# Attention outputs normalised with queries on partitions instead of after a DMA move

## The chip, the cores and the metric

The kernel runs on one core of one Trainium2 chip. The metric is the device time of one execution in microseconds (us); before the change it was 5859.38 us, the median of 3 runs between 5856.24 and 5863.28. One separate execution was profiled, and everything read from the trace comes from that one.

## The reference

Sixteen sequences of 512 tokens with 256 features go through four blocks, each followed by a layer norm of the block's output added to its input. Block 1 is a state-space model (SSM) and a GELU MLP; block 2 is causal attention with 16 heads of 16 features and a mixture of 8 experts with 2 chosen per token; block 3 is full attention, 16 heads again, with low-rank additions to its four weights; block 4 is an MLP with a sine term. Both attentions are cut here to what the change touches:

```
scores = einsum('bhqd,bhkd->bhqk', q, k) / sqrt(16)      # causal mask in block 2 only
probs  = softmax(scores, axis=-1)
attn   = einsum('bhqk,bhkd->bhqd', probs, v)
attn   = attn.transpose(0, 2, 1, 3).reshape(B, S, D) @ wo.T
```

The SSM is, for each of 16 states, a first-order scan over the 512 tokens of all 256 features, multiplied by a row of C and summed over the states.

## The kernel before

One loop runs over the sequences. While the two attention layers of sequence s run (layer 0 is block 2, layer 1 is block 3), the SSM of sequence s+1 runs beside them in small pieces; the sine MLP of sequence s-1 and the GELU MLP of s+1 follow. A tile has 128 partitions; 512 tokens are four such tiles. All order is written by hand: each engine has its own program, and engines wait for each other on counted semaphores.

A layer's attention is 17 slots. Slots i = 0 to 15 take head group i//4 (4 heads) and key tile i%4. In a slot PE makes the scores of two pairs of heads (L597), ACT takes their exponentials (L836), and PE multiplies those of the slot before by the values (`values(i - 1)`, L618) into one PSUM bank `ps_o`. Each head owns 32 rows there: 16 outputs and 16 copies of the softmax sum, since the values' tile `v_strip` holds a one beside each value. Scores must have their row maxima subtracted, so DVE reduces a first copy of the scores (`row_max`, L1114) 12 tiles ahead; after the eighth tile of a group DVE splits the maxima into three bf16 parts (`split_maxima`, L1122 to L1128), PE turns them (L586), ACT copies them (L823) and SP moves them into `qT`.

When a group's four slots are through, ACT copies `ps_o` into `pv` (L851). SP then moves the 16 output rows of each head to `attnT` (a view of `fT`) and the 16 sum rows to `sums` (`zt`) by one DMA of 128 KB each, L435 and L436 in `move_pv`. DVE inverts all sums, 256 columns at a time, and multiplies (`divide(half)`, L1136 and L1138; a half is two groups). `divide(0)` stands in DVE's program at the end of slot 13, `divide(1)` behind slot 16. PE multiplies the two halves by the output weight (`add_rows`, L503), and DVE adds that to the residual (`base`, L1070). In layer 1 PE's program has two pieces of the next sequence's GELU MLP between: `gelu_in` (8 transposes, L479) before the first half and `gelu_first` (L486) between the halves.

Every second slot does one SSM step: PE spreads a row of B and one of C over partitions (L546), ACT makes `decay` (L762) and copies C's row (L767), DVE makes `drive` (L995) and scans (L1007), POOL multiplies by C (`cs`, L1394) and adds up (`acc`, L1398). In layer 1, at slot 13 the SSM's result is taken over, and at slots 15 and 16 DVE adds up and normalises it for the GELU MLP (L1042, L1049, L1014, L1059).

PSUM tiles of two banks come from three units, `UNITS[k % 3]`, which the tiles of a layer take in turn: scores for the maxima (emptied by DVE), scores for the exponentials (by ACT), and the turned maxima (by ACT). PE waits for a unit until its previous tile has been emptied.

## Time and profile before

| | us |
|---|---|
| median of 3 runs | 5859.38 |
| profiled execution, its own time | 5870.97 |
| its span, first to last instruction | 5869.2 |
| PE busy | 4248.6 (72%) |
| DVE busy | 3972.2 (68%) |
| ACT busy | 2260.2 (39%) |
| POOL busy | 1690.2 (29%) |
| DVE L1136, 128 reciprocals of 128x256 | 223.4 |
| DVE idle before L1136, waiting for the DMA of `zt` | 35.2 |
| 256 DMAs `pv` to `fT` and `zt`, each | 2.8 to landing |

Busy time counts an engine's own instructions; shares are of the span. No engine is busy throughout, so what a change is worth is read stage by stage. The mean TensorE clock that was granted is 0.837 of full speed. One sequence takes about 357 us. The rows below follow one attention layer 1 (sequence 10, 4012 to 4096 us) and the layer 0 of the next sequence (4192 to 4276 us).

### The profile page before, as it was taken

How to read it: one execution, taken by the hardware profiler on the slowest of the kernel's cores; microseconds unless marked ns; L12 is line 12 of the kernel's file. 1: busy time of each engine (PE TensorE's matmuls, PEld its weight loads, DVE VectorE, ACT ScalarE, POOL GpSimd, SP SyncE). 2: the span in 40 equal slices, each digit the busy share in tenths (PEclk: the TensorE clock that was granted, in tenths of full speed). 3: DMA queues.
4: the chain of work that ended last, by engine and by line, in shares of the span. 5: the costliest groups of instructions: out<-in, count | busy, mean ns of one | idle time of the engine just before them, and what ended most of it. 6: DMA issues, size and time to landing. Idle time of an engine off the chain costs nothing. (4 is left out here: it accounts for less than half of the span.)

```text
span 5869.2 us, 65117 instructions
## 1 busy us (share of the span) xinstructions
PE 4248.6 (72%) x18192; PEld 2047.7 (35%) x18192; DVE 3972.2 (68%) x6552; ACT 2260.2 (39%) x3269; POOL 1690.2 (29%) x1275
## 2 busy tenths in 40 slices
PE   2577777777777777777777777777777776777877
PEld 0233324333243433324333243332434333243332
DVE  5576676767767576775766767677675767757655
ACT  2234434243443434433344342434424344332423
POOL 5342331323323142330423313233231423303200
PEclk9888778797887988888787897878979888887988
DMA  2110111101111101111101111011111111111011
GB/s 66 36 31 21 44 39 44 38 12 44 44 40 39 33 28 37 44 38 39 44 12 44 41 42 38 12 44 44 42 37 31 29 38 44 38 39 44 8 44 44
DMA packets 117068, 216.77 MB, mean 37 GB/s; under 512 B 15600, under 2 KB 87216, under 8 KB 104128
## 3 DMA queue, kind: packets, MB, share of 16 engines
q1 hardware_dynamic: 116672, 212.02, 12.9%
q8 instruction: 184, 3.01, 0.2%
q14 instruction: 212, 1.74, 0.1%
HBM read 118.11 MB, written 58.72 MB: 30 GB/s over the span
## 5 line engine op out<-in xcount | busy, mean ns | idle before, releaser
L1114 DVE TENSOR_REDUCE mx<-ps_u 128x2 f32<-128x1024 f32 (+3 forms) x1024 | 1004.9, 1017 | 305.9 <-PE ps_u L578 150.9
L836 ACT ACTIVATE wide<-ps_u 128x1024 f32<-128x1024 f32 (+3 forms) x1024 | 851.0, 863 | 595.1 <-PE ps_u L597 322.9
L1394 POOL TENSOR_TENSOR cs<-state,c_row 128x512 f32<-128x512 f32 x480 | 755.9, 1575 | 985.0 <-ACT c_row L767 811.6
L575 PE MATMUL ps_u<-qkT 96*128 96x512 bf16 (+3 forms) x2048 | 720.7, 436 | 306.8 <-DMA qkT<-scratch 234.6
L1007 DVE TENSOR_TENSOR_SCAN state<-decay,drive 128x512 f32<-128x512 f32 x512 | 673.0, 1345 | 133.9 <-POOL cs L1394 110.5
L1398 POOL TENSOR_TENSOR acc<-acc,cs 128x512 f32<-128x512 f32 x480 | 700.8, 1460 | 70.2 <-POOL cs L1394 64.4
L597 PE MATMUL ps_u<-qkT 99*128 99x512 bf16 (+3 forms) x2048 | 642.5, 395 | 89.1 <-DMA qkT<-m_rows 72.8
L618 PE MATMUL ps_o<-wide,v_strip 128*32 128x512 f32 (+3 forms) x4096 | 506.6, 570 | 20.8 <-ACT wide L836 10.5
L1373 POOL TENSOR_SCALAR ve<-mv 128x4 f32<-128x4 f32 x80 | 18.8, 235 | 1648.3 <-DVE mv L1018 1648.3
L575 PEld LDWEIGHTS ps_u<-qkT 96*128 96x128 bf16 x2048 | 208.4, 114 | 707.0 <-issue 299.3
L546 PE MATMUL ps_b<-bc_parts,pick 96*128 96x512 bf16 x512 | 230.2, 450 | 253.7 <-DVE drive L995 194.9
L705 PE MATMUL ps_u<-w_exp,fT 128*128 128x512 f32 x832 | 397.6, 631 | 0.0
L823 ACT ACTIVATE m_rows<-ps_u 12x512 bf16<-12x512 f32 x128 | 74.7, 584 | 808.1 <-PE ps_u L586 808.1
L762 ACT ACTIVATE decay<-ssm_xn,a_neg 128x512 f32<-128x512 f32 x512 | 344.0, 714 | 63.2 <-DVE state L1007 62.2
L503 PE MATMUL ps_u<-w_down,wide 128*128 128x256 f32 x1024 | 268.7, 409 | 112.2 <-DVE wide L1182 112.2
L995 DVE TENSOR_TENSOR drive<-dx,ps_b 128x512 f32<-128x512 f32 x512 | 326.3, 678 | 30.3 <-PE ps_b L546 29.0
L767 ACT ACTIVATE c_row<-ps_b 128x512 f32<-128x512 f32 x256 | 153.4, 599 | 496.0 <-PE ps_b L546 496.0
L597 PEld LDWEIGHTS ps_u<-qkT 99*128 99x128 bf16 x2048 | 210.7, 109 | 331.3 <-issue 145.6
L1272 DVE SCALAR_TENSOR_TENSOR base<-ps_u,combine,base 128x256 f32<-128x256 f32 x416 | 201.3, 484 | 126.6 <-PE ps_u L705 115.2
L503 PEld LDWEIGHTS ps_u<-w_down,wide 128*128 128x128 f32 x1024 | 199.0, 200 | 218.0 <-DVE wide L1182 163.3
L1136 DVE RECIPROCAL zt<-zt 128x256 f32<-128x256 f32 x128 | 223.4, 1745 | 35.2 <-DMA zt<-pv 35.2
L479 PE MATMUL ps_u<-ident,xn 128*128 128x128 f32 x512 | 98.3, 355 | 203.1 <-DVE xn L1032 110.0
(197 smaller groups left out, 6534.5 us busy)
## 6 DMA issues: line engine op xcount, KB each, us to landing
qkT<-scratch SPq DMA_DIRECT2D x384, 256.0 KB, 5.0
scratch<-wide SPq DMA_DIRECT2D x128, 384.0 KB, 4.6
fT<-pv SPq DMA_DIRECT2D x128, 128.0 KB, 2.8
zt<-pv SPq DMA_DIRECT2D x128, 128.0 KB, 2.8
x_tok<-in_x SPq DMA_DIRECT2D x16, 512.0 KB, 3.6
out<-base SPq DMA_DIRECT2D x16, 512.0 KB, 3.0
qkT<-m_rows SPq DMA_DIRECT2D x384, 4.0 KB
w_exp<-in_w_exp SPq DMA_DIRECT2D x1, 2048.0 KB
```

The lines of the kernel that those rows point to most:

```text
L503: mm = pe.matmul(bank[:, t // 2, t % 2 * D:(t % 2 + 1) * D], src[:, k, t * P:(t + 1) * P], w[:, k, :], start=(k == 0 and t % 2 == 0), stop ...
L575: mm = pe.matmul(bank[:, j, 0:n], qT[0:KQK, h, qt * P:(qt + 1) * P], kT[0:KQK, h, 0:n], start=True, stop=bool(l))
L597: mm = pe.matmul(bank[:, j, 0:L - q0], kT[0:KQK + MROWS, h, kt * P:(kt + 1) * P], qT[0:KQK + MROWS, h, q0:L], start=True, stop=bool(l))
L618: mm = pe.matmul(bank[j * STRIP:(j + 1) * STRIP, q0:L], v_strip[:, kt, h * STRIP:(h + 1) * STRIP], prob[i % 2][:, j // 2, j % 2, 0:L - q0] ...
L705: mm = pe.matmul(bank[:], fT[:, k, t * P:(t + 1) * P], w_exp[:, k, e2 * 2 * D:(e2 + 1) * 2 * D], start=(k == 0), stop=(k == KD - 1))
L762: act.activation(decay[half], dT[:, half, :], ACT.Exp, scale=a_neg[:, half, n:n + 1]).then_inc(decay_ready, 1)
L836: act.activation(prob[i % 2][:, u, :, 0:n], bank[:, :, 0:n], ACT.Exp, scale=QK_SCALE).then_inc(g.evac["main", "act"], 1)
L995: ins = dve.tensor_tensor(drive[half], dx[:, half, :], bank[:], ALU.mult)
L1007: dve.tensor_tensor_scan(state[half][:], decay[half], drive[half], 0.0, ALU.mult, ALU.add).then_inc(state_ready, 1)
L1114: dve.tensor_reduce(mx[:, qt, h:h + 2], bank[:, :, 0:n], AX.X, ALU.max).then_inc(g.evac["main", "dve"], 1)
L1394: pool.tensor_tensor(dst, state[half][:], c_row[n % 2][:], ALU.mult).then_inc(state_used, 1)
L1398: pool.tensor_tensor(acc[:, half, :], acc[:, half, :], cs[half][:], ALU.add).then_inc(y_ready, 1)
```

## The change

Instead of SP moving outputs and sums, PE transposes `pv` of each group (four 128x128 transposes, `outputs_over`) so that queries lie on partitions, into a two-bank unit `t` which takes a turn in the rotation. DVE there inverts one sum per head and query (128x16 elements) and multiplies the 256 outputs by it, straight from PSUM, into `o_tok` (`normalise_outputs`). Per half, four transposes (`outputs_back`) and one ACT copy (`outputs_in`) bring the result back to `attnT`. `v_strip` now holds each head's 16 values and then its 16 ones, where values and ones alternated.

```diff
@@ slot_uses
+                if i % T == 1 and i // T:
+                    names.append((f"t{l}_{i // T - 1}", "dve"))
+                if i == 2 * T + 2:
+                    names.append((f"a{l}_0", "act"))
@@ attn_uses
-                    + [(f"wo{l}", "dve", (0, 1), "sum")])
+                    + [(f"t{l}_{NG - 1}", "dve", UNITS[2], "main"), (f"a{l}_1", "act", UNITS[1], "a"),
+                       (f"wo{l}", "dve", UNITS[0], "sum")])
@@ v_heads
-            return v_strip[:, t, :].rearrange("p (h d c) -> p h d c", d=HD, c=2)[:, :, :, 0]
+            return v_strip[:, t, :].rearrange("p (h c d) -> p h c d", d=HD, c=2)[:, :, 0, :]
@@ SP
-            def move_pv(seq, l, gr):
-                g.wait_evac(sp, seq, f"o{l}_{gr}")
-                half, r0 = gr // 2, gr % 2 * GH * HD
-                sp.dma_start(attnT[r0:r0 + GH * HD, half, :], pv[gr % 2][0:P:2, :]).then_inc(pv_moved[gr], 16)
-                sp.dma_start(sums[r0:r0 + GH * HD, half, :], pv[gr % 2][1:P:2, :]).then_inc(pv_moved[gr], 16)
...
-                    for gr in range(NG):
-                        move_pv(seq, l, gr)
-                        if gr + 2 < NG:
-                            move_m(seq, l, gr + 2)
+                    for gr in range(2, NG):
+                        move_m(seq, l, gr)
@@ PE
+            def outputs_over(seq, l, gr):
+                bank = g.wait_free(pe, seq, f"t{l}_{gr}")
+                g.wait_evac(pe, seq, f"o{l}_{gr}")
+                for t in range(T):
+                    mm = pe.transpose(bank[:, 0, t * P:(t + 1) * P], pv[gr % 2][:, t * P:(t + 1) * P], ident[:])
+                mm.then_inc(g.filled["main"], 1)
+            def outputs_back(seq, l, half):
+                bank = g.wait_free(pe, seq, f"a{l}_{half}")
+                g.wait_evac(pe, seq, f"t{l}_{2 * half + 1}")
+                for t in range(T):
+                    mm = pe.transpose(bank[:, 0, t * P:(t + 1) * P], o_tok[:, t, :], ident[:])
+                mm.then_inc(g.filled["a"], 1)
@@ PE, attention slots
+                    if i % T == 1 and i // T:
+                        outputs_over(seq, l, i // T - 1)
                     if i:
                         values(i - 1)
                     if i % T == 2 and i // T + 1 < NG:
                         maxima_out(i // T + 1)
+                    if i == 2 * T + 2:
+                        outputs_back(seq, l, 0)
@@ ACT
+            def outputs_in(seq, l, half):
+                bank = g.wait_filled(act, seq, f"a{l}_{half}")
+                act.activation(attnT[:, half, :], bank[:, 0, :], ACT.Copy).then_inc(g.evac["a", "act"], 1)
...
-                        if gr >= 2:
-                            act.wait_ge(pv_moved[gr - 2], (seq * 2 + l + 1) * 2 * 16)
                         act.activation(pv[gr % 2][:], bank[:], ACT.Copy).then_inc(g.evac["main", "act"], 1)
...
+                    if i == 2 * T + 2:
+                        outputs_in(seq, l, 0)
@@ DVE
-                def divide(half):
-                    for gr in (2 * half, 2 * half + 1):
-                        dve.wait_ge(pv_moved[gr], (seq * 2 + l + 1) * 2 * 16)
-                    for part in range(2):
-                        own = slice(part * L // 2, (part + 1) * L // 2)
-                        step(dve.reciprocal(sums[:, half, own], sums[:, half, own]))
-                        step.wait()
-                        dve.tensor_tensor(attnT[:, half, own], attnT[:, half, own], sums[:, half, own],
-                                          ALU.mult).then_inc(attn_ready, 1)
+                def normalise_outputs(gr):
+                    bank = g.wait_filled(dve, seq, f"t{l}_{gr}")[:, 0, :].rearrange("p (t h c) -> p t h c", t=T, h=GH)
+                    step(dve.reciprocal(recip[:], bank[:, :, :, HD]))
+                    step.wait()
+                    own = o_tok[:, :, gr % 2 * GH * HD:(gr % 2 + 1) * GH * HD].rearrange("p t (h d) -> p t h d", d=HD)
+                    dve.tensor_tensor(own, bank[:, :, :, 0:HD], recip[:].unsqueeze(3).to_broadcast([P, T, GH, HD]),
+                                      ALU.mult).then_inc(g.evac["main", "dve"], 1)
...
-                    if i == NSLOT - 3:
-                        divide(0)
-                divide(1)
+                    if i % T == 1 and i // T:
+                        normalise_outputs(i // T - 1)
+                normalise_outputs(NG - 1)
```

PE's program at a layer's end is put in another order too, as the rows of it show. On DVE, in slots 9 and 10 of layer 1, before (`L1126` to `L1128` end the split of the last group's maxima, L1007 is the SSM's scan):

```order
L1126 CAST m_cols<-mrest 128x4x4
L68 REGISTER_ALU
L1128 TENSOR_TENSOR m_cols<-mrest,m_cols 128x4x4
L1001 REGISTER_ALU
L1003 REGISTER_ALU
L1007 SCALAR_TENSOR_TENSOR state<-decay,drive 128x512
```

and now, with the reciprocal and product of `normalise_outputs`:

```order
L1150 CAST m_cols<-mrest 128x4x4
L68 REGISTER_ALU
L1152 TENSOR_TENSOR m_cols<-mrest,m_cols 128x4x4
L98 REGISTER_ALU
L1157 RECIPROCAL recip<-ps_u 128x16
L68 REGISTER_ALU
L1160 TENSOR_TENSOR zt<-ps_u,recip 128x4x64
L1025 REGISTER_ALU
L1027 REGISTER_ALU
L1031 SCALAR_TENSOR_TENSOR state<-decay,drive 128x512
```

Two instructions now stand between the maxima and the scan of slot 10; the same pair stands at the ends of slots 5 and 13.

On PE, at the end of layer 1, before (L618 is the last `values`, L479 `gelu_in`, L503 the output weight, L486 `gelu_first`; a row with L689 or L68 is a wait):

```order
L618 MATMUL ps_o<-wide,v_strip 32x512 x4
L479 MATMUL ps_u<-ident,xn 128x128 x8
L68 REGISTER_ALU
L689 ISA
L503 MATMUL ps_u<-w1o,fT 128x256 x2
L689 REGISTER_ALU
L503 MATMUL ps_u<-w1o,fT 128x256 x2
L68 ISA
L68 REGISTER_ALU
L486 MATMUL ps_o<-decay,w_fc 128x512 x2
L689 ISA
L503 MATMUL ps_u<-w1o,fT 128x256 x2
```

and now (L499 the output weight, L568 `outputs_over`, L475 `gelu_in`, L576 `outputs_back`, L482 `gelu_first`):

```order
L630 MATMUL ps_o<-wide,v_strip 32x512 x4
L499 MATMUL ps_u<-w1o,fT 128x256 x4
L68 REGISTER_ALU
L568 MATMUL ps_u<-ident,pv 128x128 x4
L68 REGISTER_ALU
L475 MATMUL ps_u<-ident,xn 128x128 x8
L68 REGISTER_ALU
L576 MATMUL ps_u<-ident,zt 128x128 x4
L68 ISA
L482 MATMUL ps_o<-decay,w_fc 128x512 x2
L68 REGISTER_ALU
L499 MATMUL ps_u<-w1o,fT 128x256 x4
```

The first half of the output weight has moved ahead of `gelu_in`, eight transposes have joined, and the last half stands behind `outputs_back` and `gelu_first`. (A product in fp32 shows as two instructions in the trace, so L503 x4 here is x8 there.)

## Rows read from the trace of the kernel before

**Rows 1.** Windows of core 0: per engine busy us (instructions); granted clock, DMA share, GB/s.
```profile
4012.00:4058.00 46.00, 39.05 (x198) 10.37 (x196) 43.77 (x54) 34.56 (x44) 23.22 (x17) 0.96 0.04 13
...
4086.30:4095.10 8.80, 8.55 (x28) 6.38 (x28) 4.24 (x6) 3.25 (x4) 0.00 (x0) 0.72 0.02 6
...
4206.00:4248.00 42.00, 32.35 (x275) 15.41 (x274) 39.50 (x54) 27.07 (x45) 22.21 (x16) 0.94 0.08 27
...
4262.00:4274.50 12.50, 9.06 (x25) 5.19 (x25) 7.34 (x7) 1.19 (x2) 10.85 (x8) 0.50 0.06 22
```

**Rows 2.** Timeline of POOL, end of layer 1: start, us, operation, [idle before <-releaser].
```profile
4056.07 2.11 POOL L1394 TENSOR_TENSOR cs<-state,c_row 128x512 f32<-128x512 f32 x1 [2.04 <-DVE state L1007]
```

**Rows 3.** Timeline of DVE, end of layer 1 of the same sequence.
```profile
4069.49 1.42 DVE L1042 SCALAR_TENSOR_TENSOR acc<-hT,dp,acc 128x512 f32<-128x512 f32 x2 [6.39 <-POOL acc L1398]
...
4070.82 1.75 DVE L1136 RECIPROCAL zt<-zt 128x256 f32<-128x256 f32 x1
...
4084.94 1.38 DVE L1059 TENSOR_SCALAR xn<-xn,front_mv,front_rs 128x256 f32<-128x256 f32 x4 [1.67 <-POOL front_rs L1375]
...
4095.06 1.29 DVE L1070 TENSOR_TENSOR base<-ps_u,base 128x512 f32<-128x512 f32 x2 [4.49 <-PE ps_u L503]
```

**Rows 4.** Timeline of PE, end of layer 1.
```profile
4086.47 1.94 PE L479 MATMUL ps_u<-ident,xn 128*128 128x128 f32 x8 [5.75 <-DVE xn L1059]
...
4088.20 3.37 PE L503 MATMUL ps_u<-w1o,fT 128*128 128x256 f32 x8
...
4091.41 1.88 PE L486 MATMUL ps_o<-decay,w_fc 128*128 128x512 f32 x4
```

**Rows 5.** Timeline of POOL, late slots of layer 0 of the next sequence.
```profile
4244.80 2.10 POOL L1394 TENSOR_TENSOR cs<-state,c_row 128x512 f32<-128x512 f32 x1 [1.62 <-DVE state L1007]
...
4252.88 1.27 POOL L1394 TENSOR_TENSOR cs<-state,c_row 128x512 f32<-128x512 f32 x1
...
4259.91 2.11 POOL L1394 TENSOR_TENSOR cs<-state,c_row 128x512 f32<-128x512 f32 x1 [1.49 <-DVE state L1007]
```

**Rows 6.** Timeline of DVE, end of the same layer 0.
```profile
4252.96 1.75 DVE L1136 RECIPROCAL zt<-zt 128x256 f32<-128x256 f32 x1
...
4265.73 1.23 DVE L1007 TENSOR_TENSOR_SCAN state<-decay,drive 128x512 f32<-128x512 f32 x1 [2.38 <-POOL cs L1394]
...
4274.52 1.29 DVE L1070 TENSOR_TENSOR base<-ps_u,x 128x512 f32<-128x512 f32 x2 [2.17 <-PE ps_u L503]
```

**Rows 7.** Timeline of PE, end of the same layer 0.
```profile
4263.31 3.78 PE L503 MATMUL ps_u<-w0o,fT 128*128 128x256 f32 x8
```

**Rows 8.** Instructions of single lines, min/median/max ns, and one line's idle time.
```profile
L1136 DVE RECIPROCAL zt<-zt x128: 1721/1744/1754, 340.8 to 5814.2; 128x256 f32<-128x256 f32 x128
...
  DMA zt<-pv: 35.2, 16
...
L1251 DVE RECIPROCAL gate<-gate x16: 177/178/178, 377.5 to 5683.5; 128x4 f32<-128x4 f32 x16
...
L1104 DVE TENSOR_TENSOR v_strip<-ps_u,rowv x32: 407/408/416, 428.6 to 5732.1; 128x256 f32<-128x256 f32 x32
...
L1138 DVE TENSOR_TENSOR fT<-fT,zt x128: 424/426/1436, 342.6 to 5816.0; 128x256 f32<-128x256 f32 x128
```

**Rows 9.** Timelines of the last sequence, which has no SSM beside: ends of its two layers.
```profile
5661.90 1.75 DVE L1136 RECIPROCAL zt<-zt 128x256 f32<-128x256 f32 x1 [13.83 <-DMA zt<-pv]
...
5807.87 1.99 PE L503 MATMUL ps_u<-w1o,fT 128*128 128x256 f32 x8
...
5808.01 0.60 ACT L851 ACTIVATE pv<-ps_o 128x512 f32<-128x512 f32 x1 [1.19 <-PE ps_o L618]
...
5812.05 1.75 DVE L1136 RECIPROCAL zt<-zt 128x256 f32<-128x256 f32 x1 [16.04 <-DMA zt<-pv]
...
5818.55 1.29 DVE L1070 TENSOR_TENSOR base<-ps_u,base 128x512 f32<-128x512 f32 x2 [2.17 <-PE ps_u L503]
```

**Rows 10.** The costliest group of the page's section 5.
```profile
L1114 DVE TENSOR_REDUCE mx<-ps_u 128x2 f32<-128x1024 f32 (+3 forms) x1024 | 1004.9, 1017 | 305.9 <-PE ps_u L578 150.9
```

More of the change, by code:

```diff
@@ L217, in build @@
         attnT = fT
-        sums = zt
+        o_tok = zt[:, 0, :].rearrange("p (t c) -> p t c", c=P)
         wide = sb("wide", [P, KF, L])
@@ L239, in build @@
         pv = [sb(f"pv{k}", [P, L]) for k in range(2)]
+        recip = sb("recip", [P, T, GH])
         logit = sb("logit", [P, T, E])
@@ L292, in build @@
         m_moved = [sem(f"m_moved{k}") for k in range(2)]
-        pv_moved = [sem(f"pv_moved{k}") for k in range(NG)]
-        pv_done, attn_ready = sem("pv_done"), sem("attn_ready")
+        pv_done = sem("pv_done")
         gate_in, gate_exp = sem("gate_in"), sem("gate_exp")
@@ L325, in slot_uses @@
                 else:
-                    out.append((name, engine, UNITS[k % 3], "main"))
+                    out.append((name, engine, UNITS[k % 3], "a" if name[0] == "a" else "main"))
                     k += 1
@@ L341, in build @@
                   + lin("moe", T * E // 2, "dve", [(5,), (6,), (2,), (3,), (4,)]) + attn_uses(1),
-                  {"main": sem("main_filled"), "sum": sem("sum_filled")},
-                  {("main", "act"): sem("main_evac_act"), ("main", "dve"): sem("main_evac_dve"), ("sum", "dve"): sem("sum_evac")})
+                  {"main": sem("main_filled"), "sum": sem("sum_filled"), "a": sem("a_filled")},
+                  {("a", "act"): sem("a_evac"), ("main", "act"): sem("main_evac_act"), ("main", "dve"): sem("main_evac_dve"), ("sum", "dve"): sem("sum_evac")})
         b = Banks({(7,): ps_b[:]}, lin("xT", KD, "dve", [(7,)]) + lin("dbc", 1, "dve", [(7,)]) + lin("dt", KD, "dve", [(7,)])
@@ L682, in main @@
                     attention(seq, l, ssm)
+                    bank = g.wait_free(pe, seq, f"wo{l}")
+                    g.wait_evac(pe, seq, f"a{l}_0")
+                    add_rows(bank, w["o"], attnT, 0, KD)
+                    outputs_over(seq, l, NG - 1)
                     if l and ssm is not None:
                         gelu_in(ssm)
-                    bank = g.wait_free(pe, seq, f"wo{l}")
-                    for k in range(KD):
-                        add_rows(bank, w["o"], attnT, k, KD,
-                                 lambda part: pe.wait_ge(attn_ready, ((seq * 2 + l) * KD + k) * 2 + part + 1))
-                        if l and k == 0 and ssm is not None:
-                            gelu_first(ssm)
+                    outputs_back(seq, l, 1)
+                    if l and ssm is not None:
+                        gelu_first(ssm)
+                    g.wait_evac(pe, seq, f"a{l}_1")
+                    add_rows(bank, w["o"], attnT, 1, KD)
                     if l == 0:
@@ L866, in main @@
                 attention(seq, 0, ssm)
+                outputs_in(seq, 0, 1)
                 evac_affine(seq, "moeT", fT, V_G2, V_B2)
@@ L875, in main @@
                     gelu_in(ssm)
+                outputs_in(seq, 1, 1)
             def sine_mlp(seq, prev):
```

## The prediction, made before the changed kernel ran

> **What bounds the kernel now.** I read the windows by stage first, then the timelines of DVE, POOL and PE over one layer 1 and the layer 0 after it, then the rows of the single lines, and last the sequence that has no SSM beside it.
>
> In the slots of layer 1 DVE is busy 43.77 of 46 us, and in those of layer 0 39.50 of 42, while PE, ACT and POOL have room [rows 1]. So the slots go at DVE's pace: what DVE gains there is given back one for one, and what it is given it passes on. The slots end in POOL's last steps of the SSM: in layer 1 POOL waits for a DVE state until 4056.07 [rows 2] and then works without a break until DVE, idle for 6.39, takes the sum at 4069.49 [rows 3]. There follows the tail. In layer 1 DVE ends the front norm at 4084.94 + 1.38 = 4086.32, PE then does transposes, the output weight's first half, gelu_first and the second half [rows 4], and DVE starts base at 4095.06 [rows 3]: a tail of 8.74. In layer 0 the last scan ends at 4265.73 + 1.23 = 4266.96 and base starts at 4274.52 [rows 6]: 7.56, nearly all divide(1) and half an output weight. In layer 0's tail the granted clock is 0.50, the low of its two levels (1.2 of 2.4 GHz); in layer 1's it is 0.72 over 8.80 us [rows 1], that is about 4.9 us at the low level and the rest at full.
>
> **The divides.** 128 reciprocals of 1.744 us and as many products of 0.426 [rows 8] are at least 278 us of DVE's busy time, but little of it is on the path. In layer 1, divide(0) starts at 4070.82 behind L1042 [rows 3], where DVE would next wait for ACT; divide(1) starts with PE's transposes and ends with them and the first half's product. In layer 0, divide(0) runs from 4252.96 to 4258.6 and makes POOL wait 1.49 us for the next state [rows 5, 6]; divide(1) is in full on the tail. The DMAs that feed the divides made DVE wait 35.2 us in all, 16 times [rows 8], and of that 16.04 + 13.83 fell in the last sequence [rows 9], leaving some 5 us for the other fifteen. So removing 256 DMAs is worth next to nothing by itself.
>
> **What a normalise costs.** Neither of its two instructions is in the trace. The reciprocal of 4 elements is 178 ns and that of 256 is 1744 [rows 8], so 6.2 ns an element: 16 elements come to 0.25 us. The product has 256 elements from PSUM and SBUF; the addition of that size from PSUM and SBUF is 408 ns, and the product of two SBUF operands 426 [rows 8]. I take 0.66 for the pair with its wait; bounds are 0.6 and, if the strided operands cost a second pass, 1.1.
>
> Here a rule can be held against the rows. The addition that reads PSUM is the shorter by 18 ns. The Trainium skill, "Perfetto Trace Analysis", section Optimizing Scalar/DVE Operations, has a per-instruction access overhead for DVE of about 60 ns on SBUF and 125 on PSUM; by it each normalise would be 0.13 longer, and the 60 that lie in the slots would make an estimate of 8 us more in all. The rows do not show that penalty, and the sum leaves it out.
>
> **Layer 0, per sequence.** Normalises at slots 5 and 9 lie where DVE is the bound: 2 x 0.66 = +1.32, until POOL's chain that starts at 4244.80 [rows 5]. From there POOL works to its wait of 1.49 before 4259.91, which goes with divide(0). How much of it is gained is open: an operation of POOL takes 1.27 while DVE is in the divide and 2.10 to 2.11 beside a scan [rows 5], so scans that come forward into the divide's place stretch POOL's own. All of it gained, the last scan is 1.32 - 1.49 = 0.2 earlier; none, 1.3 later. I take +0.65, about the middle. (The Trainium skill, in the section named above, says that GpSimd and DVE share a read port which a two-port DVE operation locks; by it the whole 1.49 would be lost again, an estimate of 15 x 0.65 = 10 us more. POOL's 1.27 against 2.10 agrees in kind; the sizes are left to the rows.)
>
> The tail after the scan: normalise(3) 0.66; four transposes back, at the low clock (4088.20 - 4086.47) / 8 = 0.216 each [rows 4], 0.86, and 0.2 until they can be read; ACT's copy 0.60 [rows 9]; half an output weight at the low clock, 3.78 [rows 7]; 0.14 for hand-overs. Sum 6.24 against 7.56, so -1.3. Layer 0 is then -0.65, bounds +1.3 (nothing gained on POOL, all three normalises at 1.1) and -3.7 (POOL's gain in full, and PE at full clock: the half weight in 1.99 [rows 9] instead of 3.78, the transposes in half the time).
>
> **Layer 1, per sequence.** +1.32 again in the slots until POOL's last chain, and an estimated 0.3 since four transposes, 0.43 at full clock, stand in PE's program ahead of values and the C row whose copy POOL's step needs: +1.6. Bounds: 0 if DVE finds the time in its 2.2 idle us of 46, +2.5 for the dearer normalise. POOL's chain cannot take it up, as it has no gap. The tail from the front norm's end, T: normalise(3) stands behind it on DVE and gelu_in's unit is the one that it must empty, so PE starts at T + 0.7 instead of 0.15. Then 8 transposes 1.73, four back 0.86, and gelu_first from T + 3.3. With the clock back to full at T + 4.9 as before, gelu_first has done 1.6 of 3.4 and needs 0.9 more; the last half weight 1.9; ACT's copy lies beside gelu_first. That is T + 7.7, with hand-overs 7.9, against 8.74: -0.8. The first half weight (3.37 [rows 4]) now runs in PE's idle time before T. Bounds: clock low throughout, 0.7 + 1.73 + 0.86 + 3.4 + 3.4 = 10.1, +1.4; full throughout 5.8, -3. Layer 1 is +0.8, bounds -3 and +3.9.
>
> **Edits at nothing.** SP's m_rows moves no longer queue behind move_pv; both waited for earlier events in the same slots and PE's wait did not end on them. The two ACT copies a layer lie in idle time (ACT is busy 34.56 of 46 [rows 1]). PE gets 24 transposes a layer pair more in the slots, some 1.3 us at full clock of its 7 idle in 46. The layout of v_strip costs the product's operands nothing.
>
> **The last sequence.** From ACT's copy at 5808.01 + 0.60 to base at 5818.55 [rows 9] is 9.94: DMA, divide(1), two quarter weights. After: transposes 0.65, normalise 0.66, back 0.65, copy 0.60, half weight at 1.99 to 2.08, hand-overs 0.9: 5.5, so -4.4 for layer 1; layer 0, with the same wait, alike. Less the 1.3 of each layer's slots: 2 x -3.1 = -6.2.
>
> **Sum.** 15 x (-0.65 + 0.8) - 6.2 = -4, on the profiled execution 5870.97 - 4 = 5867. That execution is 11.6 above the median of the runs, so the forecast is 5855 us.
>
> **Rivals.** (A) PE's tails come up to full clock, since its first half weight and transposes now stand where it was idle. Layer 0 gains 1.8 in the half weight and 0.4 in the transposes, layer 1 about 2 more: 15 x 4 = 60 less, 5795 us. For it: PE works in the idle time before T. Against: at 0.50 in layer 0's tail [rows 1] the clock was low although PE had work of 3.78 just before [rows 7]. (B) The normalises are hidden, as DVE's idle time in the slots holds them and POOL's chain starts when it did: 15 x 2.6 = 39 less, 5816 us. Against it: 2.2 idle us of 46 are spread thinly. (C) Slower: the new tile takes a turn in the three PSUM units, so at slots 5 and 9 of both layers PE's next scores wait for DVE to empty it, and DVE then waits for its next scores. The price is at most one row maximum, 1.0 us [rows 10], at 4 places: 15 x 4 x 1.0 = +60, 5915 us; it decides from 0.27 us a place (15 x 4 x 0.27 = 16, which with -4 is +12). For it: DVE runs with no slack there, and its lead of 12 tiles is bounded by these units. Against: ACT's tiles in the same rotation have slack. (D) The DMA waits were the true cost and the change frees them; by rows 8 that is at most 35.2 us, and most of it is in the sum already.
>
> **Chances.** Forecast 0.45, with its own range 5838 to 5872; A 0.20; B 0.12; C 0.23; D lies inside the forecast. No change means within 0.2%, 11.7 us, about what a measurement of this kernel can tell. Faster: A and B wholly and 0.3 of the forecast, 0.45; slower: C wholly and 0.1 of the forecast, 0.28; same 0.27. The range leaves out the outer half of A and of C, about 0.2: 5797 to 5893.
>
> **What would show it.** The two normalise instructions at 0.25 and 0.41; POOL's last chain of layer 1 starting 1.6 later against the slots' begin; layer 0's tail from last scan to base 6.2, layer 1's from front norm to base 7.9; DVE's idle time before row maxima unchanged (if it grows at slots 5 and 9, C). The granted clock in both tails decides A. I am wrong if the time lost in the slots is nothing or double, or the clock in the tails is another.

## The result, and the profile after

The changed kernel takes 5827.03 us (median of 5 runs, 5821.14 to 5838.53) against 5859.38 (5 runs, 5851.94 to 5870.32): ratio 0.9946, 95% interval [0.9929, 0.9962]. Timed a second time on another occasion it gave 0.9941 [0.9927, 0.9954]. So it is about 32 us faster. The forecast was 5855, faster by 4, which the prediction counted as no change. The measured time lies inside the outer range of 5797 to 5893, but outside the forecast's own range of 5838 to 5872, between it and rival B's 5816. The profiled spans are 5869.2 and 5825.2, 44.0 apart, and it is this difference that the stages below explain. Some 12 us of it are not the change: the profiled execution of the kernel before took 11.6 more than the median, and which stages hold them is not known.

Section 1 of the page of the changed kernel, and the granted clock of section 2:

```profile
PE 4282.4 (74%) x18960; PEld 2111.2 (36%) x18960; DVE 3782.2 (65%) x6552; ACT 2291.6 (39%) x3333; POOL 1653.8 (28%) x1275
...
PEclk9888889898898978888898898988879889887988
```

DVE lost 190 us of work and the time fell by 32 to 44: most of what left DVE was off the path, as [rows 3] let one expect. The two new instructions, and DVE's row maxima:

```profile
L1157 DVE RECIPROCAL recip<-ps_u x128: 225/256/259, 315.5 to 5770.3; 128x16 f32<-128x16 f32 x128
L1160 DVE TENSOR_TENSOR zt<-ps_u,recip x128: 423/424/426, 315.8 to 5770.6; 128x256 f32<-128x256 f32 x128
L1138 DVE TENSOR_REDUCE mx<-ps_u 128x2 f32<-128x1024 f32 (+3 forms) x1024 | 1001.1, 1015 | 295.9 <-PE ps_u L590 151.5
```

A normalise is 0.256 + 0.424 us, where 0.25 + 0.41 was taken, and DVE's idle time before the row maxima is 295.9 us against 305.9 [rows 10]: the unit rotation (rival C) added no waits there; where it did add some is told below.

To find the rest I cut each sequence at marks that both traces have: the first row maximum of a layer, the end of layer 0's last scan, the end of POOL's last `acc`, the end of the front norm, and the start of `base`. Means over the fifteen sequences with an SSM beside, in us:

| stage | before | after | measured | forecast |
|---|---|---|---|---|
| layer 0: first row maximum to last scan | 76.86 | 76.24 | -0.62 | +0.65 |
| layer 0: last scan to base | 7.47 | 5.81 | -1.66 | -1.3 |
| base to layer 1's first row maximum | 74.02 | 73.93 | -0.09 | 0 |
| layer 1: first row maximum to POOL's last acc | 74.07 | 74.48 | +0.41 | +1.6 |
| POOL's last acc to the front norm's end | 16.32 | 16.04 | -0.28 | 0 |
| front norm's end to base | 8.53 | 8.18 | -0.35 | -0.8 |
| base to the next sequence's first row maximum | 97.35 | 97.52 | +0.17 | 0 |

That is -2.42 a sequence, 15 x -2.42 = -36, and -9 in the last sequence (-6.2 forecast), together -45; the first row maximum of all comes 0.9 later, which leaves the span's -44.0.

Layer 0's tail, as DVE and PE show it (timelines of the changed kernel, sequence 11):

```profile
4233.15 1.23 DVE L1031 TENSOR_TENSOR_SCAN state<-decay,drive 128x512 f32<-128x512 f32 x1 [2.39 <-POOL cs L1416]
4234.29 0.23 DVE L1157 RECIPROCAL recip<-ps_u 128x16 f32<-128x16 f32 x1
4234.55 0.42 DVE L1160 TENSOR_TENSOR zt<-ps_u,recip 128x256 f32<-128x256 f32 x1
4240.60 1.29 DVE L1094 TENSOR_TENSOR base<-ps_u,x 128x512 f32<-128x512 f32 x2 [5.62 <-PE ps_u L499]
```

```profile
4229.37 1.99 PE L499 MATMUL ps_u<-w0o,fT 128*128 128x256 f32 x8
4231.20 0.60 PE L568 MATMUL ps_u<-ident,pv 128*128 128x128 f32 x4
4235.03 1.06 PE L576 MATMUL ps_u<-ident,zt 128*128 128x128 f32 x4 [3.24 <-DVE zt L1160]
4236.78 3.78 PE L499 MATMUL ps_u<-w0o,fT 128*128 128x256 f32 x8 [0.69 <-ACT fT L809]
```

They answer to [rows 6, 7]. The steps stand as forecast: normalise, transposes back in 1.06, ACT's copy, half an output weight in 3.78 at the low clock; 6.23 here, 6.24 forecast. The first half weight now runs at full clock (1.99, was 3.78), before the scan ends. In other sequences the last half is partly at full clock too, and the mean is 5.81.

Layer 1's tail (same kernel, timeline of sequence 10):

```profile
4051.39 0.25 DVE L1157 RECIPROCAL recip<-ps_u 128x16 f32<-128x16 f32 x1
...
4052.16 1.97 PE L475 MATMUL ps_u<-ident,xn 128*128 128x128 f32 x8 [3.92 <-DVE zt L1160]
4053.92 1.06 PE L576 MATMUL ps_u<-ident,zt 128*128 128x128 f32 x4
...
4054.90 3.33 PE L482 MATMUL ps_o<-decay,w_fc 128*128 128x512 f32 x4
...
4058.07 1.89 PE L499 MATMUL ps_u<-w1o,fT 128*128 128x256 f32 x8
...
4060.00 1.29 DVE L1094 TENSOR_TENSOR base<-ps_u,base 128x512 f32<-128x512 f32 x2 [7.90 <-PE ps_u L499]
```

PE waits for normalise(3), T + 0.69 as forecast, but gelu_first takes 3.33 instead of 1.88 [rows 4], so that little is left of the 3.37 which moved away. The windows of the two tails in the changed kernel:

```profile
4234.37:4240.60 6.23, 4.84 (x12) 3.18 (x12) 0.57 (x3) 0.60 (x1) 5.91 (x5) 0.56 0.00 0
4051.47:4060.00 8.53, 7.80 (x24) 5.13 (x24) 0.60 (x4) 3.85 (x5) 0.00 (x0) 0.64 0.01 4
```

Against [rows 1]: the clock in layer 1's tail fell from 0.72 to 0.64, in layer 0's it went from 0.50 to 0.56. Over the fifteen sequences the means are 0.68 after 0.74 in layer 1, and 0.65 after 0.55 in layer 0.

POOL's last chain in layer 1, after (first, the two longest, last of eight operations):

```profile
4023.29 1.27 POOL L1416 TENSOR_TENSOR cs<-state,c_row 128x512 f32<-128x512 f32 x1 [3.62 <-DVE state L1031]
...
4027.38 1.99 POOL L1420 TENSOR_TENSOR acc<-acc,cs 128x512 f32<-128x512 f32 x1 [0.16 <-POOL cs L1416]
4029.88 1.64 POOL L1416 TENSOR_TENSOR cs<-state,c_row 128x512 f32<-128x512 f32 x1 [0.52 <-ACT c_row L785]
...
4034.32 1.26 POOL L1420 TENSOR_TENSOR acc<-acc,cs 128x512 f32<-128x512 f32 x1 [0.16 <-POOL cs L1416]
```

Before, the chain began with an operation of 2.11 [rows 2] and lasted 13.34 in the mean of the fifteen; now it starts with 1.27 and lasts 12.28. It also starts 1.47 later after the layer's first row maximum (62.20, was 60.73). Forecast were a start 1.6 later and a chain that keeps its length.

What starts the chain has changed too. Its first operation needs the state of the first of two scans and ACT's copy of C's row. Before, with the start at 4056.07 [rows 2]:

```profile
4054.77 2.34 DVE L1007 TENSOR_TENSOR_SCAN state<-decay,drive 128x512 f32<-128x512 f32 x2
4054.97 0.60 ACT L767 ACTIVATE c_row<-ps_b 128x512 f32<-128x512 f32 x1
```

and now, with the start at 4023.29:

```profile
4018.18 0.65 PE L568 MATMUL ps_u<-ident,pv 128*128 128x128 f32 x4 [1.20 <-DVE mx L1138]
...
4020.70 1.94 ACT L858 ACTIVATE wide<-ps_u 128x1024 f32<-128x1024 f32 x2 [2.03 <-PE ps_u L609]
4020.88 2.33 DVE L1031 TENSOR_TENSOR_SCAN state<-decay,drive 128x512 f32<-128x512 f32 x2
...
4022.53 0.60 ACT L785 ACTIVATE c_row<-ps_b 128x512 f32<-128x512 f32 x1
```

Before, POOL starts 0.08 behind the first scan, beside the second one. Now it starts 0.15 behind ACT's copy, in the mean 1.26 after that scan has ended: the scan ends only 0.29 later than before (60.94 after the row maximum, was 60.65), the copy 1.76 later (62.05, was 60.29). The copy is late because PE's transposes wait 1.20 for DVE to empty their PSUM unit, and the scores, ACT's exponentials and the copy stand behind them. By then both scans are over, so POOL's first operation is not lengthened, and of the eight two stand beside a scan instead of three. A wait of 0.52 for C's next row gives some of that back. (The row of POOL above names DVE as what ended its wait, because the second scan ended last; POOL's program does not wait for that one.)

In the last sequence layer 1 ends as follows; ACT's copy ends at 5768.57 and base starts 5.94 later, where it was 9.94 [rows 9]:

```profile
5767.97 0.60 ACT L871 ACTIVATE pv<-ps_o 128x512 f32<-128x512 f32 x1 [1.19 <-PE ps_o L630]
...
5770.31 0.26 DVE L1157 RECIPROCAL recip<-ps_u 128x16 f32<-128x16 f32 x1 [8.24 <-PE ps_u L568]
...
5774.51 1.29 DVE L1094 TENSOR_TENSOR base<-ps_u,base 128x512 f32<-128x512 f32 x2 [3.49 <-PE ps_u L499]
```

### The profile page after: what moved, and what is told of

It is laid out like the page before. It is cut to its first block, busy times and chain, and to the rows that moved or that the text cites. A ratio compares the mean times of both kernels' runs of the same rounds, so it can differ in the third digit from the quotient of the medians.

```text
span 5825.2 us, 66505 instructions
## 1 busy us (share of the span) xinstructions
PE 4282.4 (74%) x18960; PEld 2111.2 (36%) x18960; DVE 3782.2 (65%) x6552; ACT 2291.6 (39%) x3333; POOL 1653.8 (28%) x1275
## 4 chain that ended last, share of the span: by engine, by line
PE 37%; DVE 21%; issue 16%; POOL 9%; ACT 7%; DMA 7%; SPq 3%; DVEq 1%; ACTq 0%; POOLq 0%
PE ps_u L499 7%; PE ps_u L723 7%; DVE mx L1138 7%; POOL cs L1416 4%; PE ps_u L482 3%; DMA qkT<-scratch 3%; PE ps_o L482 3%; PE ps_u L609 3%; POOL acc L1420 3%; PE ps_u L587 3%; ACT wide L858 2%; DMA scratch<-wide 2%; DVE state L1031 2%; PE ps_u L475 2%; SPq L419 2%
## 5 line engine op out<-in xcount | busy, mean ns | idle before, releaser
L1138 DVE TENSOR_REDUCE mx<-ps_u 128x2 f32<-128x1024 f32 (+3 forms) x1024 | 1001.1, 1015 | 295.9 <-PE ps_u L590 151.5
L1416 POOL TENSOR_TENSOR cs<-state,c_row 128x512 f32<-128x512 f32 x480 | 716.3, 1492 | 1023.1 <-ACT c_row L785 870.0
L587 PE MATMUL ps_u<-qkT 96*128 96x512 bf16 (+3 forms) x2048 | 699.7, 425 | 306.1 <-DMA qkT<-scratch 236.6
L1031 DVE TENSOR_TENSOR_SCAN state<-decay,drive 128x512 f32<-128x512 f32 x512 | 705.9, 1410 | 151.4 <-POOL cs L1416 117.0
L609 PE MATMUL ps_u<-qkT 99*128 99x512 bf16 (+3 forms) x2048 | 609.1, 378 | 132.6 <-DMA qkT<-m_rows 90.6
L630 PE MATMUL ps_o<-wide,v_strip 128*32 128x512 f32 (+3 forms) x4096 | 486.1, 548 | 10.6 <-ACT wide L858 10.6
L499 PE MATMUL ps_u<-w_down,wide 128*128 128x256 f32 x1024 | 263.9, 404 | 112.1 <-DVE wide L1204 112.1
L499 PEld LDWEIGHTS ps_u<-w_down,wide 128*128 128x128 f32 x1024 | 196.4, 198 | 215.3 <-DVE wide L1204 166.8
L499 PE MATMUL ps_u<-w_proj,wide 128*128 128x256 f32 x1024 | 239.2, 379 | 0.0
L723 PEld LDWEIGHTS ps_u<-w_exp,fT 128*128 128x128 f32 x832 | 165.4, 201 | 200.5 <-issue 162.7
```

The lines of the kernel that those rows point to most:

```text
L499: mm = pe.matmul(bank[:, t // 2, t % 2 * D:(t % 2 + 1) * D], src[:, k, t * P:(t + 1) * P], w[:, k, :], start=(k == 0 and t % 2 == 0), stop ...
L587: mm = pe.matmul(bank[:, j, 0:n], qT[0:KQK, h, qt * P:(qt + 1) * P], kT[0:KQK, h, 0:n], start=True, stop=bool(l))
L609: mm = pe.matmul(bank[:, j, 0:L - q0], kT[0:KQK + MROWS, h, kt * P:(kt + 1) * P], qT[0:KQK + MROWS, h, q0:L], start=True, stop=bool(l))
L630: mm = pe.matmul(bank[j * STRIP:(j + 1) * STRIP, q0:L], v_strip[:, kt, h * STRIP:(h + 1) * STRIP], prob[i % 2][:, j // 2, j % 2, 0:L - q0] ...
L723: mm = pe.matmul(bank[:], fT[:, k, t * P:(t + 1) * P], w_exp[:, k, e2 * 2 * D:(e2 + 1) * 2 * D], start=(k == 0), stop=(k == KD - 1))
L1031: dve.tensor_tensor_scan(state[half][:], decay[half], drive[half], 0.0, ALU.mult, ALU.add).then_inc(state_ready, 1)
```

## The experiments

The edits are shown shortened, with `...` for arguments and lines left out. All ratios are to the kernel before, timed beside each on the same chip; differences between variants are differences of such ratios.

**What a normalise in the slots costs.** First, none for the first two groups:

```diff
 def normalise_outputs(gr):
     bank = g.wait_filled(dve, seq, f"t{l}_{gr}")...
+    if gr < 2:
+        dve.sem_inc(g.evac["main", "dve"], 1)
+        return
```

> The changed kernel without DVE's reciprocal and product for the first two groups of each layer (the PSUM tile is freed at once, so half of the attention output is left out). One for one: -41 us, 5786. Hidden: 0 to -14, 5813 to 5827.

Measured: 5812.25 us, ratio 0.9900 [0.9878, 0.9922], that is 0.0046 or some 27 us below the changed kernel, with an uncertainty of about 16. POOL's late chain (its last 16 operations in layer 0, its last 8 in layer 1) begins with a scan of DVE. In this trace that scan ends 54.36 us after the first row maximum in layer 0 and 60.10 in layer 1, against 54.62 and 60.94 with the normalises: 0.26 and 0.84, where 1.36 us of DVE work left each layer. DVE's idle time up to there tells where the rest went: 5.60 us without the normalises and 4.78 with them in layer 0, 3.59 and 3.16 in layer 1. So most of the first pair fits into idle time in layer 0, and about a third in layer 1; the two theories each have a part. The time lies between them, and its uncertainty reaches to both.

Then twice:

```diff
-    step(dve.reciprocal(...)); step.wait(); dve.tensor_tensor(own, ...)
+    for again in range(2 if gr < 2 else 1):
+        step(dve.reciprocal(...)); step.wait(); dve.tensor_tensor(own, ...)
```

> The changed kernel, with the reciprocal and product of the first two groups (slots 5 and 9 of both layers) done twice; the pair measures 0.26 + 0.42 us in the trace of after. If DVE's time in the slots is passed on one for one (the step of the prediction), 15 x 4 x 0.69 = +41 us over the changed kernel, some 5868. If it is mostly hidden, as the stage lengths before and after suggest (layer 0 up to its last scan 0.62 shorter, where +0.65 was forecast), at most a third of that: 5827 to 5841.

Measured: 5884.39 us, ratio 1.0025 [1.0013, 1.0038], 0.0079 or 46 us above the changed kernel: at least one for one. The same scan ends at 56.50 and 62.27: +1.88 and +1.33 for 1.36 more of work in each layer, and DVE's idle time (5.31 and 3.18) has not shrunk again. So the idle time that can take up a normalise is used up by the first pair, and a second one is charged in full. Not all of the 46 us is that: the stretch behind base (the sine and GELU MLPs, where the change touches nothing) is also 1.2 us a sequence longer in this trace, with 16.0 us at the low clock instead of 12.5, and the profiled execution, at 5899.4, is the slowest of the twelve.

**What the divides cost.** divide(0) left out, in the kernel before:

```diff
 def divide(half):
     for gr in (2 * half, 2 * half + 1):
         dve.wait_ge(pv_moved[gr], (seq * 2 + l + 1) * 2 * 16)
+    if half == 0:
+        dve.sem_inc(attn_ready, 2)
+        return
```

> The kernel before without the instructions of divide(0) in both layers (half of the outputs stay undivided; its DMAs and its wait stay). By the prediction's term divide(0) is worth 0.2 to 1.5 us a sequence in layer 0 alone, 0.85 taken: -13 us, 5846. If the slots carry the normalises one for one, the measured stages need divide(0) to be worth some 2 to 3 us a sequence: -30 to -45, 5815 to 5830.

Measured: 5865.59 us, ratio 0.9997 [0.9982, 1.0013]. In the trace layer 0's stretch up to the last scan is 0.81 shorter (76.05), and its late chain lasts 27.62 instead of 28.59, as the term of the prediction had it (0.67 net, 0.85 in the expectation); but layer 1 and the MLP stretch came out 0.7 and 0.5 longer in the same execution, and in the time nothing is left. divide(0) did not pay for the normalises.

Both left out:

```diff
+    if True:
+        dve.sem_inc(attn_ready, 2)
+        return
```

> The kernel before without both divides (all outputs stay undivided; the DMAs and the wait for them stay). Beside divide(0): layer 0's tail loses divide(1) and waits for PE alone, about 3 us a sequence, layer 1's next to nothing, the last sequence 4 a layer: -55 more than before_no_div0, some 5775 to 5795. If the DMAs' landing holds the tail instead, it stays within 15 us of before_no_div0.

Measured: 5774.83 us, ratio 0.9835 [0.9813, 0.9857]. Layer 0's tail is 2.29 us instead of 7.47: divide(1) there was worth 5.2 a sequence, 78 of the 97 us. I had expected about 3. This is the most that a cheaper divide alone could bring with the work in this order; the change gets 1.66 of the 5.2, since the path back over PE and ACT and the half weight behind it stand in the tail instead.

**The DMAs and the layout.** The kernel before without the 256 moves, and the changed kernel with the old columns of `v_strip`:

```diff
 def move_pv(seq, l, gr):
+    return
...
-        dve.wait_ge(pv_moved[gr], (seq * 2 + l + 1) * 2 * 16)
+        g.wait_evac(dve, seq, f"o{l}_{gr}")
```

> The kernel before with the divides as they were, but without the 256 DMAs that feed them (the divides work on what lies there, and wait for ACT's copy pv instead; SP's queue holds only the moves of the maxima). If the DMAs cost only DVE's shown waits: 5 us over fifteen sequences and some 3.4 for each layer of the last one, -12 us, ratio 0.998. If they also slow the slots (SP's queue ahead of m_rows, or their traffic), and so are what pays for the normalises in the changed kernel: -30 us or more, 0.995 or below.

Measured: 5868.23 us, ratio 1.0011 [0.9998, 1.0023]. The moves cost nothing that can be measured, in SP's queue or by their traffic; a gain of 12 us (0.998) lies outside the interval.

```diff
-    v_strip[:, t, :].rearrange("p (h c d) -> p h c d", d=HD, c=2)[:, :, 0, :]
+    v_strip[:, t, :].rearrange("p (h d c) -> p h d c", d=HD, c=2)[:, :, :, 0]
...
-    bank[:, :, :, HD]   bank[:, :, :, 0:HD]
+    bank[:, :, :, 1]    bank[:, :, :, 0:2 * HD:2]
```

> The changed kernel with v_strip's columns as before, a value and a one in turn, so that the reciprocal and the product read every second column. If the layout costs nothing, as the prediction has it, the time stays with the changed kernel, ratio 0.9946 within 0.0015. If strided reads or the strided writes into v_strip cost, the product's 0.42 us grows towards 0.8 and the time by up to 15 x 8 x 0.4 = 48 us, ratio up to 1.002.

Measured: 5831.4 us, ratio 0.9947 [0.9931, 0.9964]: the layout is worth nothing, as forecast.

**PE's order at the layer's end.** The first half of the output weight moved ahead of gelu_in in the kernel before, and moved behind the last transposes in the changed one:

```diff
-    if l and ssm is not None:
-        gelu_in(ssm)
     for k in range(KD):
         add_rows(bank, w["o"], attnT, k, KD, ...)
         if l and k == 0 and ssm is not None:
+            gelu_in(ssm)
             gelu_first(ssm)
```

> The kernel before with one part of the change alone: in layer 1 the output weight's first half stands ahead of gelu_in, in PE's idle time. By the prediction's reading the tail loses the 3.2 us of that half, and the clock then decides: if the low clock lasts as long after the front norm as before, the work behind runs slower and 1.5 to 2 us stay gained, 15 x 1.7 = -25 us, ratio 0.9957; if the clock is up earlier, -3.2 x 15 = -48, 0.992; if divide(1) on DVE, which ends 4.3 us after the front norm, now holds the second half, -1.5 a sequence.

Measured: 5872.08 us, ratio 1.0008 [0.9989, 1.0027]: no gain, where 25 us or more were expected, though 3.4 us of work left the tail. PE's timeline and the tail's window in this kernel show why:

```profile
4085.80 1.99 PE L503 MATMUL ps_u<-w1o,fT 128*128 128x256 f32 x8
4091.61 1.94 PE L479 MATMUL ps_u<-ident,xn 128*128 128x128 f32 x8 [3.82 <-DVE xn L1058]
4094.41 3.72 PE L486 MATMUL ps_o<-decay,w_fc 128*128 128x512 f32 x4 [0.85 <-ACT decay L775]
4097.96 1.89 PE L503 MATMUL ps_u<-w1o,fT 128*128 128x256 f32 x8
```

```profile
4091.50:4099.90 8.40, 7.39 (x20) 4.41 (x20) 4.15 (x5) 3.25 (x4) 0.00 (x0) 0.62 0.01 4
```

The half weight runs in 1.99 in the idle time, but behind the wait for DVE the clock is low until gelu_first has run in 3.72, where it took 1.88 when the half weight stood between [rows 4]. The stage from front norm to base is 8.68 in the mean, 8.53 before. What left the tail came back as the low clock's price on what stayed.

```diff
-    add_rows(bank, w["o"], attnT, 0, KD)
     outputs_over(seq, l, NG - 1)
     ...
     outputs_back(seq, l, 1)
+    add_rows(bank, w["o"], attnT, 0, KD)
```

> The changed kernel with the output weight's first half behind the last transposes instead of ahead of them, so that PE's idle time before them stays empty: in layer 0 the half weight moves behind the last scan, +2 to +3.8 us; in layer 1 +1.9 to +3.4. 15 x 4 to 15 x 7 = +60 to +105 us over the changed kernel, ratio 1.005 to 1.013. If the order gave nothing, because PE's clock then falls, ratio 0.9946 as after.

Measured: 5893.98 us, ratio 1.0051 [1.0036, 1.0066], 62 us above the changed kernel. Layer 0's tail is 7.14 (+1.33), layer 1's 10.03 (+1.85), base to layer 1's first row maximum 74.71 (+0.8) and layer 1 up to POOL's last acc 74.71 (+0.2): 4.1 us a sequence. So with the divide gone the place of the half weight counts; the order alone, with divide(1) left as it was, did not. The two runs are not the same move: this one changes both layers, before_wo0_early layer 1 alone.

**Do the added transposes lift the clock?** The granted clock of the first stretch of layer 0's slots (first to last row maximum) is 0.826 in the trace before and 0.875 after. The kernel before with `outputs_over` for three groups, and no normalise:

```diff
+    if i % T == 1 and i // T:
+        outputs_over(seq, l, i // T - 1)          # PE
...
+    if i % T == 1 and i // T:                     # DVE, ahead of divide(0)
+        g.wait_filled(dve, seq, f"t{l}_{i // T - 1}")
+        dve.sem_inc(g.evac["main", "dve"], 1)
```

> The kernel before with one part of the change alone added: PE transposes pv of the first three groups into the unit t at slots 5, 9 and 13, and DVE frees that unit without reading it (no normalise; moves and divides stay). Theory: PE's added work in the slots is what lifts the granted clock there (0.83 to 0.88 and 0.79 to 0.91 in layer 0's stages), and the slots then pay for the normalises; so clock 0.85 or more over the run and a time 10 to 25 us below before, ratio 0.996 to 0.998. Rival: the clock rises for another reason (no divide(0) in layer 0, the first half weight put elsewhere); then 24 us of PE work and a turn more of the PSUM units are added to before, clock 0.835, ratio 1.000 to 1.004.

Measured: 5907.32 us, ratio 1.0072 [1.0058, 1.0086]. The clock of that stretch did rise, to 0.867, but the time with it. Up to the scan that starts POOL's late chain the higher clock gains little in layer 0 (54.37, was 54.53), so by itself it does not pay for the normalises. The time of the whole run can't settle the theory, as the edit also costs something: layer 0's stretch up to the last scan is 0.91 longer, where at slot 13 DVE now waits 1.52 for the transposes before it may begin divide(0). Layer 1's is 0.50 longer, and its POOL chain again starts later (62.27) and lasts 12.30, with ACT's copy of C's row 0.15 ahead of it and the scan done for 1.82: the late copy and the shorter chain come with the transposes, without any normalise. The MLP stretch is 1.6 longer, with 16.0 us at the low clock against 11.8.

**A version that beats both.** The changed kernel's trace shows another wait in layer 1: PE's scores of slots 14 and 15 stand behind the transposes that take over the SSM's result, and so does everything that follows them. Rows of PE, ACT and DVE in the changed kernel:

```profile
4035.61 1.42 DVE L1066 SCALAR_TENSOR_TENSOR acc<-hT,dp,acc 128x512 f32<-128x512 f32 x2 [5.17 <-POOL acc L1420]
...
4037.96 1.91 PE L609 MATMUL ps_u<-qkT 99*128 99x512 bf16 x4
...
4044.64 0.60 ACT L802 ACTIVATE xn<-ps_b 128x512 f32<-128x512 f32 x1
4045.28 1.30 DVE L1073 TENSOR_TENSOR drive<-x_tok,xn 128x512 f32<-128x512 f32 x2 [7.62 <-ACT xn L802]
```

best1 moves those transposes and their copies behind slot 15 (with normalise(2) ahead of DVE's `acc`, since a score tile of slot 15 waits for its unit):

```diff
 # PE and ACT, attention slots of layer 1
-    if l and i in (NSLOT - 3, NSLOT - 2): scan_out(ssm, i - (NSLOT - 3))
+    if l and i == NSLOT:
+        for k in range(T // 2): scan_out(ssm, k)
```

> The changed kernel with one move: in layer 1 the transposes that take the SSM's result over (scan_out on PE and ACT) stand behind slot 15 and values(15), and normalise(2) ahead of DVE's part of it, so that slots 14 and 15 no longer wait behind POOL's last step. In the trace of after the second take-over on ACT starts 9.0 us after DVE's sum, for 2.5 us of transposes and copies; without the two slots between, the front norm ends about 5 us earlier: -75 us, ratio 0.982. If POOL's chain is stretched by the scores that now run beside it, or the clock falls, half of that: 0.988.

Measured: 5758.43 us, ratio 0.9817 [0.9803, 0.9830]. DVE's row in its trace, to be read against 4045.28 - 4035.61 above:

```profile
3992.83 1.41 DVE L1068 SCALAR_TENSOR_TENSOR acc<-hT,dp,acc 128x512 f32<-128x512 f32 x2 [3.99 <-POOL acc L1423]
...
3997.35 1.29 DVE L1075 TENSOR_TENSOR drive<-x_tok,xn 128x512 f32<-128x512 f32 x2 [3.11 <-ACT xn L803]
```

From the start of DVE's sum to the front sum it is 4.52 instead of 9.67; from the same start to the front norm's end it falls from 16.01 to 10.75 in the mean. POOL's chain is not stretched (12.32).

best2 also takes the rest of layer 1's attention out of the tail:

```diff
 # PE, layer 1
+    outputs_over(seq, l, NG - 1); scan_out(ssm, 1)
     add_rows(bank, w["o"], attnT, 0, KD); outputs_back(seq, l, 1)
     g.wait_evac(pe, seq, f"a{l}_1"); add_rows(bank, w["o"], attnT, 1, KD)
+    gelu_in(ssm); gelu_first(ssm)
 # DVE: normalise_outputs(NG - 1) ahead of front_sum; ACT: outputs_in ahead of gelu_in
```

> best1, and the rest of layer 1's attention taken out of the tail as well: normalise(3) ahead of the front sum on DVE, the transposes back and the whole output weight ahead of gelu_in on PE, the last copy ahead of gelu_in's on ACT. The tail from the front norm to the next MLP column then holds gelu_in and gelu_first alone: 2 us more a sequence than best1 if the clock is as in after, ratio 0.977; if PE's clock in that stretch falls by as much as the work that leaves it, as when the first half weight was moved in the kernel before, no more than best1.

Measured: 5737.84 us, ratio 0.9780 [0.9763, 0.9796], 2.2% below the kernel before and 1.6% below the changed one. Rows of best2:

```profile
3983.25 1.38 DVE L1088 TENSOR_SCALAR xn<-xn,front_mv,front_rs 128x256 f32<-128x256 f32 x4 [1.68 <-POOL front_rs L1405]
3984.54 1.28 DVE L1099 TENSOR_TENSOR base<-ps_u,base 128x512 f32<-128x512 f32 x2
...
3986.76 3.41 PE L482 MATMUL ps_o<-decay,w_fc 128*128 128x512 f32 x4 [0.92 <-ACT decay L798]
```

base starts right behind the front norm, so the 7.61 us of best1's tail are gone from that stage; but the stage behind base grows from 98.36 to 104.72 us, in part because gelu_in and gelu_first now stand there, in part by the clock (22.5 us at the low level against 13.8). The net is 0.0037 of the ratio, between the two expectations.

## Why the forecast came out as it did

*Layer 0's tail* (-1.3, measured -1.66) and *layer 1's tail* (-0.8, measured -0.35) had their mechanisms as described; the rows above show each step. Layer 1's misses by the clock: it was assumed back at full at T + 4.9, as before, and in the sequence shown gelu_first stays at the low level for all its 3.33 us. Rival A, full clock in both tails, did not come. One of the prediction's own signs of being wrong did: layer 1's tail has another clock.

*The last sequence* was forecast at -6.2 and measured -9: 4.24 and 3.63 for its layers' whole lengths and 1.2 between them. The tail from copy to base is 4.0 shorter in each layer, not 4.4; up to that copy, where each layer was to lose 1.3, layer 0 gained 0.23 and layer 1 lost 0.37.

*The slots* are the step that failed. "What it is given it passes on" made each pair of normalises +1.32 ahead of POOL's late chain. In layer 0 the chain starts 0.10 later (54.71, was 54.61): DVE's idle time up to the scan that starts it is 4.78 us, where it is 5.62 in the kernel before and 5.60 in the changed kernel without these normalises, so most of them went into idle time. A loss of next to nothing in the slots was the prediction's other sign of being wrong.

In layer 1 the start came 1.47 later, near the "+1.6", but that is luck. DVE's scan is 0.29 later, not 1.32, and what starts the chain is ACT's copy of C's row, for which 0.3 was taken and which is 1.76 later. "POOL's chain cannot take it up, as it has no gap" was wrong: it took up 1.06 by running shorter, since an operation of POOL costs 1.27 or some 2.1 by what DVE does beside it, and at the later start two of its operations are lengthened by a scan instead of three. That the lengths of POOL's operations depend on DVE was seen and used for layer 0 [rows 5], and not asked of layer 1. In the traces the two errors are 15 x (1.27 + 1.19) = 37 of the 41 us between the forecast's -4 and the -45; some 12 of the 41 lie in the spread of the kernel before.

What is settled of layer 0's share: from the chain's start to the last scan it takes 21.53, was 22.25. That is -0.72, where -0.67 was taken, so about half of the wait of 1.49 is regained; before_no_div0, which only leaves divide(0) out, has 21.35. How much of the normalises is charged ahead of the chain differs from one execution to the next. Six executions have the changed kernel's work there (the changed kernel twice, best1, best2, old_layout, wo0_late). The scan that starts the chain ends between 54.58 and 55.29 in them, and the whole stage lasts 76.18, 76.21, 76.24, 76.43, 76.52 and 76.91, in just the order in which the clock of its first part falls: 0.896, 0.882, 0.875, 0.866, 0.862, 0.836. The kernel before has 76.86 at 0.826, and before_wo0_early, which has the same code there, 76.69 at 0.838. At about the same clock the two kernels thus need about the same time in this stage, and the -0.62 goes with the higher clock of the changed one. What raises that clock was not isolated: transposes alone raised it, but gained only 0.16 up to the chain.

*Edits at nothing*: the DMAs and the layout cost nothing, as forecast, and rival D falls with the same run. Rival B, the normalises hidden in DVE's idle time, is nearest to what the stages show: it holds for most of them in layer 0 and about a third in layer 1, and the slack ends with the first pair. Rival C's price did not come, as no wait was added at the row maxima; its mechanism did, on PE: in layer 1 the transposes wait 0.84 and 1.20 us in the mean for DVE to empty their unit (0.24 in layer 0), which is what makes the copy of C's row late. The slots also got 32 transposes a layer pair, not the 24 of the prediction, which left out the four back at slot 10.

The rule weighed against the rows: the product that reads PSUM takes 424 ns and the one from SBUF alone 426 [rows 8]. The Trainium skill, "Perfetto Trace Analysis", section Optimizing Scalar/DVE Operations, would have it longer by some 65 ns; the trace disagrees, and the measurement decides.

## What to carry to other kernels

Sum an edit over the stage that it stands in, but ask of the chain that ends the stage which wait starts it, and whether its own operations change length when they start at another time: here another engine's wait came to start it, and a chain without a gap became a microsecond shorter. A loop that looks full can still hold idle time for a first small addition and none for a second. Work that is moved out of a tail into idle time is worth its length only if the clock holds: moving the half weight ahead in layer 1 was worth nothing alone, but once the divide no longer stood in the tails, taking that order back cost 62 us over both layers. And before tuning what stands in a tail, look at what the tail waits for: here two score slots queued behind another chain's end, and moving them was worth more than the whole change.

## What the runs showed of the hardware

- POOL's 128x512 product or sum takes 1.27 us with no scan of DVE beside it and mostly 1.99 to 2.25 beside one. Where POOL's operation starts first it can be the scans that are longer: a pair took 3.59 instead of 2.34.
- A reciprocal on DVE takes 178 ns for 4 elements a partition, 256 for 16 and 1744 for 256.
- Behind PE's wait for DVE ahead of the front norm's transposes, the products of gelu_first ran at the low level of TensorE's clock (3.33 and 3.72 us), and at full (1.88) where the half weight stood between. With that half weight moved away, the tail's clock was 0.62 over 8.40 us, where it was 0.72 over 8.80.
- The same code spent 11.8 us a sequence at the low level in the MLP stretch in the kernel before and 16.0 in before_transposes, and the stretch was 1.6 us longer with it.
